# Cross-attention on eight cores: the last rows' keys as TensorE's first work, and values and keys through Wq ahead of the first batch

## The chip, the cores and the metric

The kernel runs on the 8 cores of one Trainium2 chip. Each core does four of the 32 batches by itself; the weights are repeated on every core. The metric is the device time of the slowest core in microseconds.

## The reference

For each batch, `x` is 128 x 320 and `ctx` is 128 x 192, of which the last four rows are set apart; 8 heads of width 40.

```
query = x @ Wq;  keyt = ctx[:124] @ Wk;  valt = ctx[:124] @ Wv
hs    = mha(query, keyt, valt)                                   # "A"
ca    = ctx[124:]                                                # the last four rows
ca_q1 = einsum('btc,th->bch', ca, Wq_ca)[:, indices, :]          # 128 rows
hs1   = mha(ca_q1, x, x)                                         # "B"
hs2   = mha(hs1 @ Wq, ca @ Wk_ca, ca @ Wv_ca)                    # "C"
out   = (hs + hs2) @ Wout + b_out + x
```

## The kernel before

Every engine has one list of instructions, written out by hand, and runs it in that order; semaphores link the lists. Large products run in a high and a low part (`_h`, `_l`): ScalarE rounds an operand to the high part, VectorE or GpSimd subtracts to get the low one, and TensorE sums three products.

Ahead of the batch loop TensorE runs 8 matmuls on a tile of zeros (`warm`), then `project_first_queries` (x of batch 0 times Wq in three chunks, each behind its weights), `project_keys` for batches 0 and 1 in two halves of ten matmuls, and `transpose_queries(0)` between the halves. In the loop, batch `b` goes through `scores_B`, `project_values`, `scores_A`, `transpose_maxima`, `shifted_scores_B`, `project_queries(b + 1)`, `transpose_scores_A`, `apply_probs_B`, `transpose_queries(b + 1)` and `scores_C`, with the second half of batch `b - 1` between them. In batch 0 stand three pieces of work that are done once: `last_rows(0)` and `last_rows(1)` (the four last rows of all batches times Wk_ca and Wv_ca, which VectorE masks by head into `k2blk` and `v2blk`), and `keys_behind_wq` (Wq transposed times `k2blk`, into `b_bank`, which ScalarE's `place_g` copies to `g`). `values_through_wout` follows at the end of batch 0.

`stack_queries(n)` splits the rows of `c_raw` into three bf16 parts on VectorE, for batch 0 (`n` = 0) ahead of the loop and for batches 1 to 3 (`n` = 1, 384 columns) within batch 0. `stack_keys(b)` writes `m_st`, from which `scores_B(b)` reads; it waits for `transpose_queries(b)`, and that for `place_key_parts(b)` on ScalarE, which waits for `low_key_part(b)` on VectorE.

All loads stand in SyncE's list, in the order in which they are issued: x of batch 0, Wq in three chunks, the context of batches 0 and 1, Wk, the constants, `c_raw`, Wv, the last rows and their weights, then the rest.

## Time and profile before

| | us |
|---|---|
| median of 3 runs | 74.34 (73.71 to 74.41) |
| the profiled execution | 74.45 |
| its span on the slowest core (core 1) | 72.6 |
| spans of the eight cores | 71.3 to 72.6 |
| PE busy | 64.2 (88%) |
| DVE busy | 50.8 (70%) |
| ACT busy | 41.2 (57%) |
| POOL busy | 26.9 (37%) |
| chain that ended last | PE 55%, DVE 21%, DMA 10% |

The span runs from the first instruction to the last on one core; the profiled execution took 1.85 us more than it. PE is TensorE, DVE VectorE, ACT ScalarE, POOL GpSimd, SP SyncE with its DMA issues. Busy times of engines overlap.

### The profile page before, as it was taken

The numbers are of one execution on the slowest core, as the hardware profiler recorded it, in microseconds if no ns is written. First come the engines' busy times: TensorE is split into PE (matmuls) and PEld (weight loads), VectorE is DVE, ScalarE is ACT, GpSimd is POOL, SyncE is SP. The second block draws the span as 40 slices with busy tenths as digits, with TensorE's granted clock in tenths as the row PEclk, the third lists the DMA queues.
The fourth block names the chain that finished last, engine by engine and source line by source line (L and its number), as shares of the span: only waits on it lengthen the run. The fifth ranks groups of instructions, "written<-read, shape, count | busy, mean of one in ns | idle before, by whom it ended". The sixth has DMA issues, their size and how long they took to land.

```text
span 72.6 us, 1731 instructions; the slowest of 8 cores (71.3 to 72.6 us)
## 1 busy us (share of the span) xinstructions
PE 64.2 (88%) x620; PEld 53.6 (74%) x620; DVE 50.8 (70%) x142; ACT 41.2 (57%) x97; POOL 26.9 (37%) x47
## 2 busy tenths in 40 slices
PE   4978636999999999899999999999999998996940
PEld 1325216998899998798977998978997996893720
DVE  3063249375769998409999833999957899799950
ACT  5252448535093858997359973439990477823100
POOL 5995000000647210288490476354066466000000
PEclk9999999999999999999999999999999999999996
DMA  0968999999982000005162002000003000000023
GB/s 5 234 143 260 286 240 241 259 288 295 384 320 78 5 0 0 0 0 179 29 170 86 0 0 99 0 0 0 0 0 98 6 0 0 0 9 0 0 74 107
DMA packets 4608, 7.07 MB, mean 97 GB/s; under 512 B 840, under 2 KB 3016, under 8 KB 4600
## 3 DMA queue, kind: packets, MB, share of 16 engines
q1 hardware_dynamic: 4600, 6.96, 33.4%
q8 instruction: 5, 0.08, 0.5%
q14 instruction: 3, 0.02, 0.2%
HBM read 5.98 MB, written 0.98 MB: 96 GB/s over the span
## 4 chain that ended last, share of the span: by engine, by line
PE 55%; DVE 21%; DMA 10%; issue 4%; SPq 3%; ACT 2%; DVEq 0%
DMA wk<-in_wk 10%; PE s_bank L636 6%; PE r L473 5%; PE t_bank L645 4%; PE r L537 4%; DVE maxA L1047 4%; PE a_bank L661 4%; PE b_bank L614 3%; PE r L474 3%; PE b_bank L606 3%; DVE shift L1080 3%; PE a_bank L548 2%; PE s_bank L575 2%; SPq L340 2%; PE r L476 2%
## 5 line engine op out<-in xcount | busy, mean ns | idle before, releaser
L445 POOL TENSOR_TENSOR p_lo<-pA,p_hi 124x512 f16<-124x512 f32 x6 | 7.0, 1165 | 11.6 <-ACT p_hi L856 10.6
L1047 DVE TENSOR_REDUCE maxB<-s_bank 128x4 f32<-128x512 f32 x8 | 5.3, 679 | 2.2 <-PE s_bank L575 2.1
L419 POOL TENSOR_TENSOR x_l<-xT,x_h 128x256 fp32r<-128x256 f32 x3 | 2.2, 732 | 11.8 <-ACT x_h L793 11.6
L1047 DVE TENSOR_REDUCE maxA<-s_bank 128x4 f32<-128x496 f32 x8 | 5.3, 664 | 1.0 <-PE s_bank L636 1.0
L636 PE MATMUL s_bank<-kT,qT 64*128 64x124 f32 x64 | 5.7, 284 | 0.0
L848 ACT ACTIVATE pB<-t_bank 128x512 f32<-128x512 f32 x8 | 4.3, 592 | 2.0 <-PE t_bank L593 2.0
L1080 DVE TENSOR_TENSOR shift<-s_bank,maxA 128x496 f32<-128x496 f32 x8 | 5.4, 670 | 0.0
L645 PE MATMUL t_bank<-ident,shift 128*124 128x128 f32 x32 | 4.9, 276 | 0.3 <-DVE shift L1080 0.3
L636 PEld LDWEIGHTS s_bank<-kT,qT 64*128 64x128 f32 x64 | 4.8, 187 | 0.3 <-issue 0.2
L1025 DVE SCALAR_TENSOR_TENSOR m_st<-r,const 128x512 bf16<-128x512 f32 x4 | 3.0, 751 | 2.9 <-PE r L537 2.8
L853 ACT ACTIVATE pA<-t_bank 124x512 f32<-124x512 f32 x8 | 4.7, 592 | 0.3 <-PE t_bank L645 0.3
L856 ACT ACTIVATE p_hi<-t_bank 124x512 f16<-124x512 f32 x8 | 4.8, 597 | 0.0
L432 POOL TENSOR_TENSOR v_lo<-v_res,v_mid 124x320 bf16<-124x320 f32 x4 | 3.1, 772 | 3.9 <-ACT v_mid L793 3.9
L711 PE MATMUL s_bank<-warm 128*128 128x512 bf16 x8 | 3.6, 631 | 1.0 <-DVE warm L974 1.0
L429 POOL TENSOR_TENSOR v_res<-v_nat,v_hi 124x320 f32<-124x320 f32 x4 | 3.1, 769 | 3.7 <-ACT v_nat L793 3.6
L661 PE MATMUL a_bank<-v_hi,p_hi 124*128 124x41 bf16 x32 | 4.4, 182 | 0.0
L606 PE MATMUL b_bank<-pB,x 128*64 128x128 f32 x64 | 4.4, 278 | 0.0
L661 PE MATMUL a_bank<-v_mid,p_lo 124*128 124x41 bf16 x32 | 4.4, 181 | 0.0
L661 PE MATMUL a_bank<-v_hi,p_lo 124*128 124x41 bf16 x32 | 4.4, 180 | 0.0
L661 PE MATMUL a_bank<-v_lo,p_hi 124*128 124x41 bf16 x32 | 4.4, 180 | 0.0
L661 PE MATMUL a_bank<-v_mid,p_hi 124*128 124x41 bf16 x32 | 4.4, 180 | 0.0
L645 PEld LDWEIGHTS t_bank<-ident,shift 128*124 128x124 f32 x32 | 3.6, 139 | 0.6 <-DVE shift L1080 0.5
(192 smaller groups left out, 214.7 us busy)
## 6 DMA issues: line engine op xcount, KB each, us to landing
x<-in_x SPq DMA_DIRECT2D x4, 256.0 KB, 9.6
xT<-in_xT SPq DMA_DIRECT2D x4, 192.0 KB, 8.3
out<-y SPq DMA_DIRECT2D x4, 160.0 KB, 1.9
wq<-in_wq SPq DMA_DIRECT2D x3, 176.0 KB, 4.3
cT<-in_cT SPq DMA_DIRECT2D x2, 256.0 KB, 7.8
wqT<-in_wqT SPq DMA_DIRECT2D x1, 512.0 KB, 7.2
wout<-in_wout SPq DMA_DIRECT2D x1, 480.0 KB, 9.4
vw<-vw_parts SPq DMA_DIRECT2D x3, 160.0 KB, 3.1
```

Source lines behind the costliest of these rows:

```text
L445: g.tensor_tensor(m.p_lo[0:SE, u, :, :], m.pA[0:SE, u, :, :], m.p_hi[0:SE, u, :, :], ALU.subtract).then_inc(s.p_split, 1)
L473: mm(dst, act_h(k), w_h[:, k, :], start=(k == 0), stop=False)
L606: last = mm(m.b_bank[slot_rows(u), ch * S:(ch + 1) * S], m.x[:, b, 2 * ch + u, :], m.pB[:, u, ch, :], start=True, stop=True)
L636: last = mm(m.s_bank[u][:, ch * SE:(ch + 1) * SE], m.qT[slot_rows(u), b % 2, ch, :], m.kT[slot_rows(u), b // 2, ch, at:at + SE], start=Tru ...
L645: last = nc.tensor.transpose(m.t_bank[u][0:SE, ch * S:(ch + 1) * S], m.shift[:, u, ch, :], m.ident[:, :])
L661: last = mm(m.a_bank[:, h * (D + 1):(h + 1) * (D + 1)], p[0:SE, u, ch, :], val[0:SE, b % 2, h, :], start=(n == 0), stop=(n == len(pairs) - 1))
L711: mm(m.s_bank[0][:, :], m.warm[:, :], m.warm[:, 0:1].to_broadcast([128, 512]), start=True, stop=True)
L848: nc.scalar.activation(m.pB[:, u, :, :], blocks(m.t_bank[u], S, PAIRS), ACT.Exp).then_inc(s.expB_made, 1)
L853: nc.scalar.activation(m.pA[0:SE, u, :, :], blocks(m.t_bank[u], SE, PAIRS), ACT.Exp).then_inc(s.expA_made, 1)
L856: nc.scalar.activation(m.p_hi[0:SE, u, :, :], blocks(m.t_bank[u], SE, PAIRS), ACT.Exp).then_inc(s.p_hi_made, 1)
L1047: v.tensor_reduce(dst, scores, AX.X, ALU.max).then_inc(sem, 1)
L1080: v.tensor_tensor(m.shift[:, u, :, :], scores_of_A(u), over(m.maxA[:, u, :], SE), ALU.subtract).then_inc(s.shifted, 1)
```

## The change

- **Loads.** SyncE issues the last rows (`caT`) and Wk_ca (`wkca`) first, 252 KB ahead of x and Wq; Wv_ca and the transposed Wq (880 KB) now stand ahead of the context, Wk and Wv. The constants, the last mask and `c_raw` are issued by ScalarE, ahead of its first activation.
- **TensorE.** The warm-up is 18 matmuls of 256 columns instead of 8 of 512. `last_rows(0)` follows it, then the first queries with 3 and 4 more warm-up matmuls between the chunks, `last_rows(1)`, the transposes, 3 warm-up matmuls, and `scores_B(0)`. `keys_behind_wq`, both halves of `project_keys(0)`, the maxima, the values and the shifted scores follow, and only then `scores_A(0)`.
- **GpSimd** takes the split of `c_raw` for batches 1 to 3 (`stack_later_queries`, six instructions instead of VectorE's four), the low parts of the first context and those of Wv.
- **VectorE** takes the rounding of the first context, masks `k2blk` between the second and third low parts of Wq and `v2blk` ahead of `scores_A(0)`, and makes the low parts of Wk within batch 0 and those of Wout behind `low_key_part(1)`.
- **ScalarE** runs `place_g` ahead of the keys' copies, and rounds Wout and `v2blk` behind `exp_B(0, 1)`.

```diff
-WARM_UP = 8
+WARM_UP, WARM_COLS = 18, 256
+WARM_BEFORE_CHUNK, WARM_BEFORE_SCORES = (3, 4), 3
@@ block.sync
+            sp.dma_start(m.caT[:], caT).then_inc(s.ca_loaded, 16)
+            sp.dma_start(m.wkca[:], wkca).then_inc(s.ca_loaded, 16)
             sp.dma_start(m.xT[:, 0, :, :], xT[0]).then_inc(s.xT_loaded[0], 16)
             for k in range(NX):
                 sp.dma_start(m.wq[:, k, :], wq[:, k, :]).then_inc(s.wq_loaded[k], 16)
+            sp.dma_start(m.wvca[:], wvca).then_inc(s.wvca_loaded, 16)
+            sp.dma_start(m.wqT[:, 0:NX - 1, :], wqT[:, 0:NX - 1, :]).then_inc(s.wqT_loaded, 16)
+            sp.dma_start(m.wqT[SLOT:128, NX - 1, :], wqT[0:SLOT, NX - 1, :]).then_inc(s.wqT_loaded, 16)
             sp.dma_start(m.cT[:, 0, :, :], cT[0]).then_inc(s.cT_loaded[0], 16)
             sp.dma_start(m.wk[:, :, :], wk).then_inc(s.wk_loaded, 16)
...
@@ block.gpsimd
+            stack_later_queries()
+            split_context(0)
+            split_value_weights()
             split_x(1)
@@ block.tensor
+                    if k > 0:
+                        keep_warm(WARM_BEFORE_CHUNK[k - 1])
                     pe.wait_ge(s.wq_rounded, k + 1)
...
+            keep_warm(WARM_UP)
+            last_rows(0, m.wkca, m.a_bank)
             project_first_queries()
...
+            last_rows(1, m.wvca, m.r1)
             pe.wait_ge(s.ident_made, 1)
             transpose_queries(0)
-            project_keys(0, 1, m.t_bank[1])
+            keep_warm(WARM_BEFORE_SCORES)
...
                 scores_B(b)
                 if b == 0:
-                    last_rows(0, m.wkca, m.a_bank)
+                    keys_behind_wq()
...
+                    project_keys(0, 0, m.t_bank[0])
+                    pe.wait_ge(s.wk_split, 4)
+                    project_keys(0, 1, m.t_bank[1])
+                    transpose_maxima(b)
                 project_values(b)
...
+                else:
+                    shifted_scores_B(b)
                 scores_A(b, range(2))
@@ block.scalar
+            act.dma_start(m.const[:, :], const).then_inc(s.const_loaded, 16)
...
+                act.dma_start(m.c_raw[at:at + NM * T, :, :], c_rows).then_inc(s.c_loaded, 16)
             act.wait_ge(s.p3_zeroed, 1)
@@ block.vector
+            stack_first_queries()
+            mask_last_rows(0, m.a_bank, m.k2blk)
+            low_part(m.wq, m.wq_h, m.wq_l, NX, s.wq_rounded, s.wq_split, SCALE, range(NX - 1, NX))
...
-                    stack_queries(1)
+                    key_residue(b + 1)
                     low_v2()
-                    key_residue(b + 1)
+                    low_key_part(b + 1)
                     low_weights(m.wout, m.wout_h, m.wout_l, NX, s.wout_rounded, s.wout_split, slice(SLOT, 128))
-                    low_key_part(b + 1)
```

`keep_warm(n)` runs `n` matmuls of zeros into `s_bank[0]`. In the rows below `r` is a PSUM bank for queries, values and transposes.

TensorE before, from `scores_B(0)` to `keys_behind_wq`, just ahead of `project_queries(1)`:

```order
L575 MATMUL s_bank<-m_st,c_st 128x512 x2
L548 MATMUL a_bank<-caT,wkca 128x16 x6
L473 MATMUL r<-wv_h,c_h 124x320
L474 MATMUL r<-wv_l,c_h 124x320
L476 MATMUL r<-wv_h,c_l 124x320
L473 MATMUL r<-wv_h,c_h 124x320
L474 MATMUL r<-wv_l,c_h 124x320
L636 MATMUL s_bank<-kT,qT 128x124 x8
L582 MATMUL b_bank<-ident_bf,max_parts 128x128
L548 MATMUL r<-caT,wvca 128x16 x6
L593 MATMUL t_bank<-c_full,m_st 128x128 x8
L559 MATMUL b_bank<-k2blk,wqT 128x128 x12
```

TensorE after, from the four warm-up matmuls ahead of the third chunk of the first queries to the start of `project_keys(0, 0)`:

```order
L497 MATMUL s_bank<-warm 128x256 x4
L530 MATMUL r<-wq_h,x_h 128x352
L535 MATMUL r<-wq_l,x_h 128x352
L581 MATMUL r<-caT,wvca 128x16 x6
L569 MATMUL r<-ident,q_nat 128x128 x4
L497 MATMUL s_bank<-warm 128x256 x3
L607 MATMUL s_bank<-m_st,c_st 128x512 x2
L591 MATMUL b_bank<-k2blk,wqT 128x128 x12
L558 MATMUL t_bank<-c_h,wk_h 128x256
L559 MATMUL t_bank<-c_h,wk_l 128x256
L560 MATMUL t_bank<-c_l,wk_h 128x256
```

Both `last_rows` and `keys_behind_wq` have left the stretch between `scores_B(0)` and `project_queries(1)` for the front; `project_keys(0)` has come behind them.

VectorE before, from the last shift of batch 0's scores A to the low part of `v2blk`:

```order
L1080 TENSOR_TENSOR shift<-s_bank,maxA 128x496
L1040 TENSOR_TENSOR v2blk<-r,const 128x128 x2
L1040 TENSOR_TENSOR v2blk<-r,last_mask 128x128
L1237 COPY g<-const 128x32
L1002 CAST c_hi<-c_raw 128x384
L1004 SCALAR_TENSOR_TENSOR c_res<-c_hi,const,c_raw 128x384
L1007 CAST c_mid<-c_res 128x384
L1009 SCALAR_TENSOR_TENSOR c_st<-c_mid,const,c_res 128x384
L1179 TENSOR_TENSOR v_l<-v2blk,v_h 128x256
L1181 TENSOR_TENSOR v_h<-v2blk,v_h 64x128
```

VectorE after, from `fill_queries(0)` to `stack_keys(1)`:

```order
L1107 TENSOR_TENSOR c_full<-b_bank,c_st 128x128
L1085 TENSOR_REDUCE maxA<-s_bank 128x4
L1118 TENSOR_TENSOR shift<-s_bank,maxA 128x496
L1085 TENSOR_REDUCE maxA<-s_bank 128x4
L1118 TENSOR_TENSOR shift<-s_bank,maxA 128x496
L1052 TENSOR_TENSOR m_res<-r,m_parts 128x32
L1211 TENSOR_TENSOR v_l<-v2blk,v_h 128x256
L1213 TENSOR_TENSOR v_h<-v2blk,v_h 64x128
L1057 TENSOR_TENSOR m_parts<-m_res,m_parts 128x8x4
L1219 SCALAR_TENSOR_TENSOR wout_l<-wout,wout_h 128x640
L1219 SCALAR_TENSOR_TENSOR wout_l<-wout,wout_h 64x320
L1063 SCALAR_TENSOR_TENSOR m_st<-r,const 128x512
```

The masks and the split of `c_raw` are gone from behind the last shift, and the key parts (`m_parts`) stand ahead of the low parts of Wout.

VectorE after, ahead of the first batch, from the first two low parts of Wq to `stack_keys(0)`:

```order
L1030 SCALAR_TENSOR_TENSOR wq_l<-wq,wq_h 128x352 x2
L1040 CAST c_hi<-c_raw 128x128
L1042 SCALAR_TENSOR_TENSOR c_res<-c_hi,const,c_raw 128x128
L1045 CAST c_mid<-c_res 128x128
L1047 SCALAR_TENSOR_TENSOR c_st<-c_mid,const,c_res 128x128
L1078 TENSOR_TENSOR k2blk<-a_bank,const 128x128 x2
L1078 TENSOR_TENSOR k2blk<-a_bank,last_mask 128x128
L1030 SCALAR_TENSOR_TENSOR wq_l<-wq,wq_h 64x352
L1052 TENSOR_TENSOR m_res<-r,m_parts 128x32
L1057 TENSOR_TENSOR m_parts<-m_res,m_parts 128x8x4
L1063 SCALAR_TENSOR_TENSOR m_st<-r,const 128x512
```

The third low part of Wq, on which the end of the first queries waits, stands behind four instructions of the split and three of the mask.

## Rows read from the trace of the kernel before

**Rows 1.** Chain that ended last, core 1: start, length, what.

```profile
3.05 7.29 DMA wk<-in_wk
...
12.29 0.21 PE t_bank L528
...
19.45 1.14 PE s_bank L636 x16
...
23.23 0.67 DVE v2blk L1040 x3
...
25.93 0.62 DVE c_st L1009
...
27.43 0.73 DVE wout_l L1187
...
28.19 0.49 DVE wout_l L1187
...
32.53 0.32 PE s_bank L575 x2
...
43.50 0.11 PE r L528
```

**Rows 2.** A stretch of core 1: length, busy by engine (instructions), granted clock, DMA share, GB/s.

```profile
32.46:55.00 22.54, 22.54 (x271) 19.68 (x270) 18.28 (x53) 15.90 (x41) 11.78 (x15) 1.00 0.16 45
```

**Rows 3.** Timeline, core 1, ScalarE: start, length, engine, instruction, idle before and releaser.

```profile
7.89 0.50 ACT L793 ACTIVATE wq_h<-wq 128x352 fp32r<-128x352 f32 x1 [1.42 <-DMA wq<-in_wq]
8.75 0.63 ACT L793 ACTIVATE c_h<-cT 128x512 fp32r<-128x512 f32 x1 [0.36 <-DMA cT<-in_cT]
...
11.11 0.23 ACT L793 ACTIVATE m_parts<-r 128x96 bf16<-128x96 f32 x1
...
12.15 0.36 ACT L793 ACTIVATE q_nat<-m_parts 128x192 f32<-128x192 bf16 x1
...
20.08 0.63 ACT L793 ACTIVATE c_h<-cT 128x512 fp32r<-128x512 f32 x1 [2.17 <-DMA cT<-in_cT]
```

**Rows 4.** Timeline, core 1, VectorE and TensorE at the first batch.

```profile
14.89 0.75 DVE L1025 SCALAR_TENSOR_TENSOR m_st<-r,const 128x512 bf16<-128x512 f32 x1 [1.59 <-PE r L537]
...
17.12 1.51 PE L548 MATMUL a_bank<-caT,wkca 96*128 96x16 f32 x12
18.48 0.39 PE L473 MATMUL r<-wv_h,c_h 128*124 128x320 f32 x1
...
22.27 2.94 PE L559 MATMUL b_bank<-k2blk,wqT 128*128 128x128 f32 x24
```

**Rows 5.** Stretches of core 4, columns as in group 2.

```profile
7.00:8.00 1.00, 0.53 (x2) 0.19 (x1) 0.35 (x1) 0.50 (x1) 0.00 (x0) 1.00 0.56 172
9.00:11.00 2.00, 0.00 (x0) 0.00 (x0) 1.11 (x4) 1.57 (x4) 0.00 (x0) 0.50 1.02 270
15.00:16.00 1.00, 1.00 (x9) 1.00 (x8) 1.00 (x3) 0.46 (x1) 0.00 (x0) 0.84 1.12 305
```

**Rows 6.** Timeline, core 1: VectorE, and GpSimd beside it.

```profile
6.09 0.36 POOL L451 MEMSET wout_l<- 64x320 f32 x1
...
24.95 0.95 DVE L1007 CAST c_mid<-c_res 128x384 bf16<-128x384 f32 x1
...
24.90 0.78 POOL L432 TENSOR_TENSOR v_lo<-v_res,v_mid 124x320 bf16<-124x320 f32 x1 [1.64 <-ACT v_mid L793]
...
59.46 1.68 POOL L439 TENSOR_TENSOR xb<-x,bias 128x320 f32<-128x320 f32 x2
...
59.61 0.77 DVE L1133 TENSOR_TENSOR sh<-s,max 128x32 f32<-128x32 f32 x1
...
66.01 0.18 DVE L1133 TENSOR_TENSOR sh<-s,max 128x32 f32<-128x32 f32 x1
```

**Rows 7.** GpSimd's groups by shape: count, busy us, mean ns, idle before.

```profile
L445 POOL TENSOR_TENSOR p_lo<-pA,p_hi 124x512 f16<-124x512 f32 x6 | 7.0, 1165 | 11.6 <-ACT p_hi L856 10.6 <-POOL p_lo L445 1.0
...
L388 POOL CAST ident_bf<-ident 128x128 bf16<-128x128 f32 x1 | 0.3, 289 | 0.1
```

More of the change, by code:

```diff
@@ L468, in _, with keep_warm @@
             mm = nc.tensor.matmul
+            def keep_warm(n):
+                for _ in range(n):
+                    mm(m.s_bank[0][:, 0:WARM_COLS], m.warm[:, :], m.warm[:, 0:1].to_broadcast([128, WARM_COLS]),
+                       start=True, stop=True)
             def split_chain(dst, act_h, act_l, w_h, w_l, n, chunks):
@@ L709, in _ @@
             pe.wait_ge(s.warm_zeroed, 1)
-            for _ in range(WARM_UP):
-                mm(m.s_bank[0][:, :], m.warm[:, :], m.warm[:, 0:1].to_broadcast([128, 512]), start=True, stop=True)
+            keep_warm(WARM_UP)
+            last_rows(0, m.wkca, m.a_bank)
             project_first_queries()
-            pe.wait_ge(s.wk_zeroed, 4)
-            pe.wait_ge(s.wk_split, 2)
-            project_keys(0, 0, m.t_bank[0])
-            pe.wait_ge(s.wk_split, 4)
+            last_rows(1, m.wvca, m.r1)
             pe.wait_ge(s.ident_made, 1)
             transpose_queries(0)
-            project_keys(0, 1, m.t_bank[1])
+            keep_warm(WARM_BEFORE_SCORES)
             pe.wait_ge(s.ident_bf_made, 1)
@@ L843, in copy_queries, with place_g @@
                 copy(m.qT[:, b % 2, :, :], blocks(m.r0, 128, PAIRS), s.qT_copied)
+            def place_g():
+                act.wait_ge(s.g_made, 1)
+                act.wait_ge(s.g_zeroed, 1)
+                for u in range(2):
+                    copy(m.g[slot_rows(u), :, :, u, 0:HT].rearrange("p b c n -> p c b n"),
+                         m.b_bank[slot_rows(u), :].rearrange("p (c b n) -> p c b n", c=PAIRS, b=B),
+                         s.g_placed, scale=SCALE)
             def exp_B(b, u):
```

159 lines of the change are left out of this document (81 added, 78 removed).

## The prediction, made before the changed kernel had run

> **What bounds the kernel now.** I read the spans first, then the chain of waits, then the timeline of core 1 up to 33 us. The slowest core has a span of 72.6 us in an execution of 74.45, so 1.85 us lie around it; the sum is made against 74.45, which is 0.1 above the median of 74.34. In the chain [rows 1] the reader should see three stretches. Up to 10.3 us it is a load, Wk. From there TensorE works through the keys of batches 0 and 1 at a spacing of 0.21 us for 256 columns, which is the 1.2 GHz level; the same matmul later in the kernel is spaced 0.11 us, the 2.4 GHz level [rows 1]. The scores A of batch 0 start at 19.45, and from then on VectorE holds the chain: its masks begin at 23.23, the split of `c_raw` ends at 26.55 (25.93 and 0.62), the low parts of Wout take 0.73 and 0.49, and `scores_B(1)` starts at 32.53. From there to 55 us TensorE is busy all of 22.54 us [rows 2], with work that the change leaves as it is. So the change is worth what it moves the start of `scores_B(1)`, and I work out that one time.
>
> **Loads.** Landings are read from ScalarE's waits [rows 3]: Wq's third chunk, 720 KB into the list, is rounded at 7.89; the first context, 976 KB, at 8.75; the second context, 4090 KB, at 20.08. Wk (1296 KB) landed at 10.34 [rows 1]. Now 252 KB of the last rows and 116 KB from ScalarE's list (constants and `c_raw`) share the way. The second chunk of Wq comes to 912 KB, so about 8.4 by the first two of these; the third to 1088 KB, between 8.75 and 10.34, about 9.2; Wk to 2544 KB, by the line from 10.34 to 20.08 about 14.7, 4.4 us later than before.
>
> **The first queries.** The low part of Wq's second chunk ends near 9.5 (landing 8.4, ScalarE 0.5, VectorE 0.5, which is about ScalarE's time for the same chunk). Then VectorE has, in its new order, the split for batch 0 (1.2 us, half of the 2.5 us that 384 columns took [rows 1], as the instructions have a fixed part), three masks (0.7) and the third low part (0.5): 11.9, and with the last matmul 12.2. From there the steps are those of before: the key parts started at 11.11 and their placing ended at 12.51 [rows 3], 1.4 us; transposes 0.5 at the high level; so `m_st` starts at 14.1 instead of 14.89 [rows 4]. `last_rows(1)`, some 1.4 us at the high level before (17.12 to 18.48) [rows 4], runs from 12.2 to 13.6 and just fits beside the placing.
>
> **Up to the scores A.** `m_st` takes 0.75, so `scores_B(0)` starts at 14.9. TensorE then has 0.35 of scores, 2.7 for `keys_behind_wq` (24 parts, 22.27 to 24.95, [rows 4]), twenty key matmuls at 0.115 (2.3), and 0.9 for values and the transposed maxima (18.48 to 19.45, [rows 4, 1]). That is 21.15; the shifted scores wait for ScalarE's copy of the second half of the keys, 0.3 more. Scores A start at 21.45, **2.0 us later** than before. Wk at 14.7 and its low parts, which VectorE reaches at 17 behind the two maxima, are in time for the keys at 17.95, with 0 to 0.5 us to spare.
>
> **Behind the scores A.** Before, 3.78 us passed from their start to the first mask. `c_full` (0.2) is now ahead of them: **-0.2**. The masks and the split, from 23.23 to 26.55, are gone from behind the last shift: **-3.3**. Wout's low parts, 0.73 and 0.49, come behind the key parts, where TensorE still has transposes to do: **-1.2**. What hides them is `transpose_queries(1)` and `transpose_scores_A(0, 1)`, 1.1 us; without that cover they cost 0.1 to 0.2 again. The sum so far is 2.0 - 0.2 - 3.3 - 1.2 = -2.7 us: `scores_B(1)` at 29.8, and 71.75 for the kernel.
>
> **What GpSimd's new work costs.** It gets six instructions of 384 columns. Two have two inputs: between 0.78 for 320 columns [rows 6] and 1.17 for 512 [rows 7], so 0.9 each; four have one, from 0.29 for 128 columns [rows 7], taken as 0.5 each. That is 3.8 us, from 6.45, when its memsets end [rows 6], to about 10.3; nothing waits for their result before `scores_B(1)`. But VectorE may. A cast of 384 columns took 0.95 us beside GpSimd's `v_lo`, and ended 0.22 us after it; and `sh`, 32 columns from two inputs in SBUF, took 0.77 us when it began 0.15 us after GpSimd's two `xb` and 0.18 us at 66.01, when GpSimd had nothing left to do [rows 6]. So such an instruction of VectorE stands still until GpSimd's ends. The low parts of Wq and the split for batch 0 are of this kind, and they are on the path. The bounds are 0 (they never meet) and 3.8 (all of GpSimd's work goes ahead of them). 3.0 us of GpSimd's 3.8 fit ahead of VectorE's split at 9.5, less some 0.3 in which it waits itself; I take **+1.1**. The Trainium skill says the same in SBUF — State Buffer, SBUF: two separate sides: the pair of ports that VectorE and GpSimd share is an exclusive lock, held for a whole instruction, and VectorE needs it in its fast modes or with two SBUF inputs. By that rule the trace agrees (0.77 against 0.18 us); a sum that ignored it would be 71.75, one with it is 72.85.
>
> **Edits that I cost at nothing.** ScalarE's four DMA issues stand ahead of its table load; at half a microsecond each, more than such an issue takes in SyncE's list, they end with the load and its test before 4.6, and x, now 444 KB into the list, does not land earlier than about 5; without that cover every rounding would start later by the difference. VectorE rounds the first context (about 0.6 us) behind `m_st`, while TensorE has `keys_behind_wq`, and GpSimd's two low parts of it (0.7 each by [rows 6]) end near 16.7, ahead of the keys at 17.95. The low parts of Wv on GpSimd end near 18.3, and the values need them at 20.3. ScalarE's Wout and `v2blk` (1.6 us) follow `exp_B(0, 1)` and end near 24.9, when the second shift ends.
>
> **The clock.** Before, core 4 had its first chunks of queries at the high level (1.00 from 7 to 8 us), fell to a granted 0.50 while it waited for Wk with TensorE idle from 9 to 11, and came back within 15 to 16, in the midst of its keys [rows 5]. On core 1 the column reads 1.00 but the spacing says 1.2 GHz until 16.4. After the change TensorE starts real work at 4.8 instead of 5, with warm-up matmuls between the chunks, but it idles from about 10.2 to 11.9, waiting for the third low part. I take the high level from `last_rows(1)` on; a short fall costs nothing if the level is back by 12.2.
>
> **The forecast** is 74.45 - 2.7 + 1.1 = **72.9 us**, -1.6; its own range is 72.0 to 73.7.
>
> **Rivals.**
>
> *No meeting on the port.* GpSimd's split is over, or falls into VectorE's idle time between the chunks of Wq. For it: ScalarE, and VectorE behind it, sat idle between those chunks before, 1.42 us ahead of the third [rows 3]. Against: 3.8 us do not fit from 6.45 to 9.5. It gives 71.8.
>
> *The clock falls for a short time.* It is low when `last_rows(1)` begins and back before the scores. `last_rows(1)` takes 2.9 instead of 1.44, and it stands ahead of the transposes (0.85 against 0.5): +1.8 on the forecast is 74.7, less what TensorE's wait for `m_st` gives back when the port has held up VectorE, about 0.5: 74.2, no change.
>
> *The clock is still low behind `scores_B(0)`: slower than before.* The idle stretch ahead of the third chunk takes it down, as the wait for Wk did on core 4, and the slowest core is the one on which it comes back last. Besides the 1.3 us above, `keys_behind_wq` runs at twice its spacing: up to 2.7 more. With half of it, +2.6 on the forecast is 75.5. It makes the change a loss as soon as more than three of those 24 matmuls run at the low level (1.6 - 1.3 is 0.3, each costs 0.11). For it: core 4 fell although it had worked at 7 to 8 us [rows 5]. Against: in the new order only some 1.7 us are idle, not 2 to 3.
>
> *The change does not bring its work forward.* Wk lands after 17.5, as 1.9 us of loads stand ahead of it that were behind. The keys then set the scores A as before; with 1 us more the time is 73.9.
>
> **How the numbers follow.** Forecast 0.42, no meeting 0.12, short fall 0.18, long fall 0.22, late Wk 0.06. Within 1% (73.7 to 75.2), about what a measurement of this kernel can tell from no change, lie the short fall and the late Wk, and the long fall's lower end. Faster: 0.42 + 0.12 and some of the late Wk and the short fall, 0.57. Slower 0.20, the same 0.23. The range reaches from 71.4, a little under the first rival for the fixed parts that I have rounded up, to 75.4, into the long fall.
>
> **What would show it.** Right: `scores_B(0)` near 16 and scores A near 22.5 (both with the 1.1), `scores_B(1)` near 31; VectorE's split for batch 0 above 1.2 us with GpSimd's instructions between its own; matmuls of 256 columns spaced 0.11 from the first key on; no mask behind the last shift. Wrong: a spacing of 0.21 in `keys_behind_wq`'s neighbourhood, an idle TensorE in front of `project_keys(0, 0)` that ends with Wk, or VectorE's low parts of Wk (two SBUF inputs, beside GpSimd's low parts of Wv) arriving later than TensorE. A loss behind 33 us that the start of `scores_B(1)` does not show would refute the frame of the whole sum.

## The result, and the profile after

| | before | after |
|---|---|---|
| median | 74.38 us (73.71 to 74.45, 4 runs) | 78.23 us (78.06 to 78.57, 4 runs) |
| ratio | | 1.055 (1.046 to 1.064): slower |
| profiled execution | 74.45 us | 78.57 us |
| span of its slowest core | 72.6 us (core 1) | 76.7 us (core 2) |
| `scores_B(1)` there | 32.5 us | 36.6 us |

I had forecast 72.9 us, and a range of 71.4 to 75.4. The kernel became 3.9 us slower.

The chain of waits of core 2 after (start, time, what), against [rows 1]:

```profile
2.59 7.06 DMA wq<-in_wq
...
10.90 1.05 DVE c_res L1042
...
14.55 2.37 PE r L581 x12
16.93 0.95 PE r L569 x4
17.90 0.76 DVE m_st L1063
...
19.40 4.91 PE b_bank L591 x24
...
27.82 0.99 PE s_bank L670 x16
```

The load at its head is now Wq, no longer Wk. Scores A (L670) start at 27.82 instead of 19.45. From there to `scores_B(1)` it is 8.8 us instead of 13.1: the chain has no mask and no split there any more, as forecast. Behind `scores_B(1)` TensorE is as busy as it was [rows 2]; before, 40.1 us of the span lay behind its start, and now 40.1 (76.7 less 36.6). So all of the loss arises ahead of scores A. But TensorE had been nearly full there before the change too, which the prediction did not read from its trace. The row gives the length, then the busy time of TensorE, its weight loads, VectorE, ScalarE and GpSimd, from the start of scores A to `scores_B(1)` on core 1:

```profile
19.45:32.46 13.01, 12.73 (x124) 12.05 (x124) 8.99 (x21) 9.69 (x23) 4.75 (x6) 1.00 0.19 71
```

TensorE was busy for 12.73 of the 13.01 us; what the change took from it in that stretch was 4.2 us of `last_rows(1)` and `keys_behind_wq`, and some 0.4 of maxima and shifted scores.

Core 2 there, first ScalarE's timeline (start, time, engine, line, operation, what; idle time before it), against [rows 3]:

```profile
6.63 0.52 ACT L828 ACTIVATE x_h<-xT 128x384 fp32r<-128x384 f32 x1 [2.19 <-DMA xT<-in_xT]
7.85 0.50 ACT L828 ACTIVATE wq_h<-wq 128x352 fp32r<-128x352 f32 x1 [0.70 <-DMA wq<-in_wq]
9.67 1.10 ACT L828 ACTIVATE wq_h<-wq 128x352 fp32r<-128x352 f32 x2 [1.32 <-DMA wq<-in_wq]
```

then VectorE's:

```profile
10.90 1.04 DVE L1042 SCALAR_TENSOR_TENSOR c_res<-c_hi,const,c_raw 128x128 f32<-128x128 bf16 x1
...
12.47 0.35 DVE L1047 SCALAR_TENSOR_TENSOR c_st<-c_mid,const,c_res 128x128 bf16<-128x128 bf16 x1
...
13.33 0.51 DVE L1030 SCALAR_TENSOR_TENSOR wq_l<-wq,wq_h 64x352 fp32r<-64x352 f32 x1
```

GpSimd's, against [rows 6, 7]:

```profile
8.85 0.51 POOL L425 CAST c_hi<-c_raw 128x384 bf16<-128x384 f32 x1 [2.17 <-issue]
9.46 1.25 POOL L427 TENSOR_SCALAR c_res<-c_hi,const 128x384 f32<-128x384 bf16 x1
10.79 1.00 POOL L430 TENSOR_TENSOR c_res<-c_res,c_raw 128x384 f32<-128x384 f32 x1
...
12.45 1.39 POOL L435 TENSOR_SCALAR c_st<-c_mid,const 128x384 bf16<-128x384 bf16 x1
13.93 0.92 POOL L438 TENSOR_TENSOR c_st<-c_st,c_res 128x384 bf16<-128x384 bf16 x1
```

and TensorE's, against [rows 4]:

```profile
13.89 0.66 PE L535 MATMUL r<-wq_l,x_h 128*128 128x352 f32 x1 [1.25 <-DVE wq_l L1030]
14.35 2.58 PE L581 MATMUL r<-caT,wvca 96*128 96x16 f32 x12
16.77 1.09 PE L569 MATMUL r<-ident,q_nat 128*128 128x128 f32 x4
...
19.33 4.98 PE L591 MATMUL b_bank<-k2blk,wqT 128*128 128x128 f32 x24
```

Three things are to be seen. The second and third chunk of Wq are rounded back to back at 9.67; before, the third was at 7.89. VectorE's `c_res` starts 0.11 us after a two-input instruction of GpSimd (10.79 to 11.79), takes 1.04 us instead of 0.35 and ends behind it. And `last_rows(1)` takes 2.58 us, the transposes 1.09 and `keys_behind_wq` 4.98, where 1.4, 0.63 and 2.94 are their times at the high level of 2.4 GHz.

Against the forecast (with the 1.1 us for the port) that makes, stage by stage: the last product of the first queries 0.9 us late (13.89 for 13.0), the way to `m_st` 1.8 us longer (4.0 for 2.2), from there to scores A 2.6 us longer (9.9 for 7.3), and 0.4 us behind them. The sum is 5.7 us, the whole miss of the profiled execution (78.57 for 72.9).

### The profile page after: what moved, and what is told of

Read it like the earlier page. It is cut to its first block, busy times and chain, and to the rows that moved or that the text cites. A ratio compares the mean times of both kernels' runs of the same rounds, so it can differ in the third digit from the quotient of the medians.

```text
span 76.7 us, 1774 instructions; the slowest of 8 cores (74.5 to 76.7 us)
## 1 busy us (share of the span) xinstructions
PE 68.8 (90%) x640; PEld 58.6 (76%) x640; DVE 50.4 (66%) x135; ACT 40.2 (52%) x96; POOL 36.0 (47%) x57
## 4 chain that ended last, share of the span: by engine, by line
PE 50%; DVE 24%; DMA 9%; ACT 6%; issue 4%; SPq 2%
DMA wq<-in_wq 9%; PE b_bank L591 6%; PE s_bank L670 4%; PE r L503 4%; DVE maxA L1085 3%; DVE shift L1118 3%; PE t_bank L679 3%; PE r L581 3%; PE r L569 3%; PE b_bank L640 3%; PE r L504 2%; PE b_bank L648 2%; ACT p_hi L900 2%; PE a_bank L695 2%; PE s_bank L607 2%
## 5 line engine op out<-in xcount | busy, mean ns | idle before, releaser
L497 PE MATMUL s_bank<-warm 128*128 128x256 bf16 x28 | 6.8, 421 | 1.0 <-DVE warm L1012 1.0
L497 PEld LDWEIGHTS s_bank<-warm 128*128 128x128 bf16 x28 | 3.8, 148 | 2.7 <-DVE warm L1012 1.0
L670 PE MATMUL s_bank<-kT,qT 64*128 64x124 f32 x64 | 5.7, 282 | 0.0
L405 POOL TENSOR_TENSOR c_l<-cT,c_h 128x256 fp32r<-128x256 f32 x2 | 1.5, 728 | 8.3 <-DVE c_h L1229 4.3
L591 PEld LDWEIGHTS b_bank<-k2blk,wqT 128*128 128x128 f32 x24 | 4.8, 309 | 0.4 <-issue 0.4
L591 PE MATMUL b_bank<-k2blk,wqT 128*128 128x128 f32 x24 | 5.0, 399 | 0.0
L670 PEld LDWEIGHTS s_bank<-kT,qT 64*128 64x128 f32 x64 | 4.9, 187 | 0.1
```

Source lines behind the costliest of these rows:

```text
L497: mm(m.s_bank[0][:, 0:WARM_COLS], m.warm[:, :], m.warm[:, 0:1].to_broadcast([128, WARM_COLS]), start=True, stop=True)
L591: last = mm(m.b_bank[:, ch * 128:(ch + 1) * 128], m.wqT[:, j, ch * 128:(ch + 1) * 128], m.k2blk[:, j, :], start=(j == 0), stop=(j == NX - 1))
L670: last = mm(m.s_bank[u][:, ch * SE:(ch + 1) * SE], m.qT[slot_rows(u), b % 2, ch, :], m.kT[slot_rows(u), b // 2, ch, at:at + SE], start=Tru ...
```

## Experiments

Each is given against the kernel before on the same chip; that ran at 74.5 to 74.9 us. The predictions under each were written before it ran.

**One part of the change in the kernel before.** *Its loads alone* (`b_loads`):

```diff
+            sp.dma_start(m.caT[:], caT).then_inc(s.ca_loaded, 16)
+            sp.dma_start(m.wkca[:], wkca).then_inc(s.ca_loaded, 16)
             sp.dma_start(m.xT[:, 0, :, :], xT[0]).then_inc(s.xT_loaded[0], 16)
...
+            sp.dma_start(m.wvca[:], wvca).then_inc(s.ca_loaded, 16)
+            sp.dma_start(m.wqT[:, 0:NX - 1, :], wqT[:, 0:NX - 1, :]).then_inc(s.wqT_loaded, 16)
             sp.dma_start(m.cT[:, 0, :, :], cT[0]).then_inc(s.cT_loaded[0], 16)
...
@@ block.scalar
+            act.dma_start(m.const[:, :], const).then_inc(s.const_loaded, 16)
```

> The kernel before with the order of loads of the change alone: the last rows and Wk_ca ahead of x and Wq, Wv_ca and the transposed Wq ahead of the context, the constants, the last mask and the rows of c_raw issued by ScalarE. No instruction of TensorE, VectorE or GpSimd moves. Theory: this is the part of the loss that comes from loads. x is rounded near 6.2 us instead of 3.6 and Wq's third chunk near 9.7 instead of 7.9; and Wk, 2.5 MB instead of 1.3 MB into the list, lands 4 to 5 us later, and here its keys stand ahead of the transposes, so scores_B(1) comes 3 to 4.5 us later: 77.5 to 79 us. If the keys did not wait for Wk, only the 1.5 to 2 us of x and Wq would show: 76. Rival, that the loads are hidden by the low level of the clock, under which TensorE works through the same keys anyway: under 75.

79.67 us, ratio 1.066 (1.059 to 1.074). The timeline of core 6, ScalarE and then TensorE:

```profile
6.89 0.52 ACT L787 ACTIVATE x_h<-xT 128x384 fp32r<-128x384 f32 x1 [2.46 <-DMA xT<-in_xT]
...
14.44 0.83 ACT L787 ACTIVATE wk_h<-wk 128x320 fp32r<-128x320 f32 x2 [0.51 <-DMA wk<-in_wk]
```

```profile
10.74 0.49 PE L497 MATMUL r<-wq_l,x_h 128*128 128x352 f32 x1
15.59 0.55 PE L520 MATMUL t_bank<-c_h,wk_h 128*128 128x256 f32 x1 [4.35 <-DVE wk_l L1175]
```

x is late here as in the changed kernel, and TensorE waits 4.35 us for Wk, which landed at 14.4; I had forecast 14.7 for the changed kernel. So the new order of loads costs the old order of work 5 us. The new order of work hides the landing of Wk, but not x and Wq.

*Wout's low parts behind the key parts* (`b_wout`), and with them *GpSimd's split of `c_raw`* (`b_pool_wout2`; `b_pool_wout` is the same kernel, for which I had forecast 71 to 72 us, and gave 0.998, 0.995 to 1.002; one of its ten executions took 300.8 us, for a reason that no run shows, and is not in the ratio). In `b_wout` `stack_queries(1)` stays where it is:

```diff
@@ block.gpsimd
+            stack_later_queries()
@@ block.vector
-                    stack_queries(1)
                     low_v2()
                     key_residue(b + 1)
-                    low_weights(m.wout, m.wout_h, m.wout_l, NX, s.wout_rounded, s.wout_split, slice(SLOT, 128))
                     low_key_part(b + 1)
+                    low_weights(m.wout, m.wout_h, m.wout_l, NX, s.wout_rounded, s.wout_split, slice(SLOT, 128))
```

> The kernel before with one move: VectorE makes the low parts of Wout behind the key parts of batch 1 instead of ahead of them. By my sum this takes 1.2 us from the chain, and transposes hide it: 73.1 to 73.5. If the values through Wout wait for the low parts instead, the gain is under 0.4 us.

> The kernel before with GpSimd's split of c_raw for batches 1 to 3 and Wout's low parts behind the key parts, once more, for a profile. It ran at 74.5, no faster than before. If the sum for the stretch behind the scores A of batch 0 is right, that stretch is shorter by 2.5 to 3.7 us, and as much has been lost ahead of it, where GpSimd's six instructions lie beside VectorE's low parts of Wk. If the sum is wrong, the stretch is as long as before and something else ends last in it.

`b_wout`: 74.4 us, 0.993 (0.989 to 0.997). `b_pool_wout2`: 74.9 us, 0.999 (0.996 to 1.003). Together they take 3.7 us (2.5 and 1.2, [rows 1]) from VectorE's chain, and that gives next to nothing: both stay short of their forecasts. The chain of `b_pool_wout2`, core 4, says why:

```profile
19.85 1.09 PE s_bank L660 x16
...
21.10 1.30 PE r L572 x12
...
22.74 2.88 PE b_bank L583 x24
25.61 0.16 PE r L497
```

It is TensorE from end to end: `last_rows(1)` (L572) and `keys_behind_wq` (L583) had been running beside VectorE's masks and split, with 0.3 us to spare (12.73 of 13.01 us, above). From scores A to `scores_B(1)` it is 12.7 us here instead of 13.0 to 13.1, and TensorE is busy for all of them. VectorE and TensorE were both the bound. To gain anything, the change had to move both, and so it moved 4.2 us of TensorE's work to the front, where loads and the low level of the clock are.

**One part of the changed kernel undone or moved.**

*More matmuls of zeros* (`a_warm`):

```diff
-WARM_UP, WARM_COLS = 18, 256
-WARM_BEFORE_CHUNK, WARM_BEFORE_SCORES = (3, 4), 3
+WARM_UP, WARM_COLS = 22, 256
+WARM_BEFORE_CHUNK, WARM_BEFORE_SCORES = (6, 8), 3
...
+                    if k == NX - 1:
+                        keep_warm(14)
                     pe.wait_ge(s.wq_split, k + 1)
...
             last_rows(0, m.wkca, m.a_bank)
+            keep_warm(6)
```

> The changed kernel with more warm-up matmuls: 22 at the start instead of 18, 6 behind the last rows' keys, 6 and 8 instead of 3 and 4 between the chunks, 14 ahead of the last low product of the first queries. If the low clock level in the last rows' values, the transposes and the keys behind Wq is what costs (4.0 us of the 6.4 by which the scores A of batch 0 are late against my sum), the time falls by 2 to 4 us, to 74 to 76, and the keys behind Wq are spaced 0.115 us on every core. If the late loads and the shared port are the cause, it stays at 78.

77.82 us, 1.041 (1.033 to 1.049): not the 74 to 76 that I had forecast, but within 0.4 us of what I had given for the late loads and the port. Yet the level was high: `last_rows(1)` took 1.41 us on all cores, `keys_behind_wq` 2.94 on five and 4.27 to 4.57 on three. `scores_B(1)` came at 34.2 to 35.6 us, and the last product of the first queries started at 13.5 to 15.5 us, behind more zeros, instead of 13.1 to 14.6. Core 0, TensorE, VectorE and GpSimd, shows what takes the place of the low level:

```profile
17.93 2.95 PE L593 MATMUL b_bank<-k2blk,wqT 128*128 128x128 f32 x24
21.63 0.36 PE L560 MATMUL t_bank<-c_h,wk_h 128*128 128x256 f32 x1 [0.75 <-issue]
```

```profile
19.64 3.20 DVE L1209 SCALAR_TENSOR_TENSOR wk_l<-wk,wk_h 128x160 fp32r<-128x160 f32 x4
19.56 1.79 POOL L445 TENSOR_TENSOR wv_l<-wv,wv_h 128x320 fp32r<-128x320 f32 x2
```

Behind `keys_behind_wq` TensorE sits idle for 0.75 us. Its list waits there for two of the four low parts of Wk, which take VectorE 3.20 us beside GpSimd's low parts of Wv; beside an idle GpSimd they take 1.02 (`a_mend`, core 4). In the changed kernel they take 2.5 on every core. From the start of `keys_behind_wq` to scores A it is 7.3 to 7.4 us on six of its eight cores, whether those 24 matmuls take 3.4 us or 4.0, 7.4 on the five cores here where they take 2.94, and 8.3 on core 2. So of the 2.0 us that the low level adds to them on core 2 about 1.0 reaches scores A.

*The third low part of Wq ahead of split and masks* (`a_lowfirst`):

```diff
+            low_part(m.wq, m.wq_h, m.wq_l, NX, s.wq_rounded, s.wq_split, SCALE, range(NX - 1, NX))
             stack_first_queries()
             mask_last_rows(0, m.a_bank, m.k2blk)
-            low_part(m.wq, m.wq_h, m.wq_l, NX, s.wq_rounded, s.wq_split, SCALE, range(NX - 1, NX))
```

> The changed kernel with one move on VectorE: the third low part of Wq ahead of the split of c_raw for batch 0 and of the mask of the last rows' keys. If VectorE's new order in front of the first queries costs, the end of the first queries comes some 2.5 us earlier (from 14.5 to 12), and the time falls by 1 to 2.5 us, more if TensorE's idle stretch of 1.3 to 1.6 us in front of it was what kept the clock low. If the loads alone set that stretch, the time stays within 0.3 us of 78.2.

77.15 us, 1.039 (1.031 to 1.047), at the lower end of the forecast. `last_rows(1)` started at 12.5 to 13.7 us instead of 13.6 to 14.9.

*GpSimd's split behind its low parts of the second context* (`a_poollate`):

```diff
-            stack_later_queries()
             split_context(0)
...
             split_context(1)
+            stack_later_queries()
             split_values(0)
```

> The changed kernel with GpSimd's split of c_raw for batches 1 to 3 behind its low parts of the second context, off the stretch of the first queries. If GpSimd's instructions hold up VectorE on the shared port, VectorE's split for batch 0 takes 1.2 us again instead of 2.2 and the time falls by about 1 us. If not, it stays, or rises where the split now stands in front of the values' low parts.

84.18 us, 1.128 (1.120 to 1.136). The chain of core 4 went through the split:

```profile
27.48 0.51 POOL c_hi L425
...
32.49 0.92 POOL c_st L438
```

I had not counted that the values' parts stand behind it in GpSimd's list. It shows what the six instructions cost where nothing hides them, 5.9 us. The half of the forecast that was about the port came true: with GpSimd's split gone from beside it, VectorE's split for batch 0 takes 1.24 us on all eight cores, and the last product of the first queries starts at 12.1 to 12.9 us. On core 4:

```profile
10.21 0.35 DVE L1042 SCALAR_TENSOR_TENSOR c_res<-c_hi,const,c_raw 128x128 f32<-128x128 bf16 x1
```

*x and Wq first, and `last_rows(0)` behind the first queries* (`a_xfirst`), and *the constants and `c_raw` back in SyncE's list behind Wq* (`a_spconst`). The first is

```diff
-            last_rows(0, m.wkca, m.a_bank)
             project_first_queries()
+            last_rows(0, m.wkca, m.a_bank)
             last_rows(1, m.wvca, m.r1)
@@ block.sync
             for k in range(NX):
                 sp.dma_start(m.wq[:, k, :], wq[:, k, :]).then_inc(s.wq_loaded[k], 16)
+            sp.dma_start(m.caT[:], caT).then_inc(s.ca_loaded, 16)
+            sp.dma_start(m.wkca[:], wkca).then_inc(s.ca_loaded, 16)
```

with the low part first as above, and the second

```diff
@@ block.scalar
-            act.dma_start(m.const[:, :], const).then_inc(s.const_loaded, 16)
...
@@ block.sync
                 sp.dma_start(m.wq[:, k, :], wq[:, k, :]).then_inc(s.wq_loaded[k], 16)
+            sp.dma_start(m.const[:, :], const).then_inc(s.const_loaded, 16)
```

> The changed kernel with x and Wq loaded ahead of the last rows and Wk_ca, as before; so the last rows' keys run behind the first queries, VectorE makes the third low part of Wq ahead of its split, and masks the keys behind the key parts. Against the run with the low part moved alone (77.15 us): if the 252 KB ahead of x and Wq are what delays the first queries, x is rounded near 3.5 to 4.5 us instead of 6.6 and the time falls by 1.5 to 3 us more, to 74 to 75.5. If the constants in ScalarE's list do it, x still comes near 5 or later and the time stays above 76.

> The changed kernel with the constants, the last mask and c_raw issued by SyncE behind Wq instead of by ScalarE at the start. Everything else is as changed. If these small transfers in a list of their own take the way from the first loads (79 and 64 GB/s between 2 and 4 us, against 268 and 176 before), x is rounded 1 to 2 us earlier and the time falls by 1 to 2 us; c_raw then lands later, which may hold up VectorE's split. If the 252 KB of the last rows do it, x stays at 6.2 to 7.1 us and the time within 0.5 us of 78.2.

77.65 us, 1.029 (1.023 to 1.035), and 78.09 us, 1.040 (1.033 to 1.047). In `a_spconst` x was rounded at 5.4 to 6.5 us instead of 6.2 to 7.1, so the small loads of ScalarE's list account for the smaller part of its lateness, and the time did not follow. In `a_xfirst` x was rounded at 4.4, when ScalarE had its table load and the first small activation behind it, and so 0.8 to 1.1 us later than in the kernel before: its own DMA issues, which I had called hidden, were no longer so. `last_rows(0)` then stood on the path beside `last_rows(1)`, both at the low level (2.57 and 2.72 us on core 6).

*`last_rows(1)` behind `keys_behind_wq`* (`a_last1back`), and this with the edits of `a_warm`, `a_lowfirst` and `a_spconst` (`a_all`):

```diff
-            last_rows(1, m.wvca, m.r1)
             transpose_queries(0)
...
                     keys_behind_wq()
+                    last_rows(1, m.wvca, m.r1)
```

> The changed kernel with last_rows(1) put back behind keys_behind_wq, where its result is first needed by the masks ahead of scores A; all else as changed. Theory (TensorE's work in series at the low level): 2.6 us of matmuls leave the path from the first queries to the transposes on the cores at the low level; there ScalarE's placing of the key parts (1.4 us behind the queries) is next, so m_st starts about 1.2 us earlier, and not at all on the cores at the high level. Behind scores_B(0) TensorE then waited 0.75 us for the low parts of Wk, and last_rows(1) fills that, for 1.4 to 2.6 us: scores A stay within 0.7 us of where they were, and the time is 77.5 to 78.5. Rival: last_rows(1) was the main cost and the kernel gains its full 2.6 us: 75.6.

> The changed kernel with four mends together: constants and c_raw back in SyncE's list behind Wq, the third low part of Wq ahead of the split, more matmuls of zeros between the loads, and last_rows(1) behind keys_behind_wq. Singly the first three gave 0.1, 1.1 and 0.4 us. Theory: x about 0.7 us earlier, the low part 1.0 us, and the high level from the first transposes on; scores_B(1) at 32 to 33 us and the time 74.5 to 75.5, so that even without its mishaps the change ends where the kernel before stood, because TensorE's 4.2 us of last rows and keys through Wq are moved, not removed. Rival: the idea was sound and only its mishaps cost; then the predicted 72.9 comes back.

79.46 us, 1.062 (1.054 to 1.070), and 78.7 us, 1.050 (1.042 to 1.058). Both missed. Without `last_rows(1)` TensorE idled 1.56 us ahead of the transposes on core 0, where `keys_behind_wq` then took 5.49 us (3.4 to 4.8 on the others), and scores A stayed at 26.1 to 27.7 us. In `a_all` the zeros themselves stood on the path: with the low part early, the 14 ahead of the last low product had nothing left to hide them (core 3):

```profile
12.45 1.73 PE L504 MATMUL s_bank<-warm 128*128 128x256 bf16 x14
13.93 0.41 PE L544 MATMUL r<-wq_l,x_h 128*128 128x352 f32 x1
```

**The new order of work, but for both `last_rows`, with all loads mended** (`a_mend`): SyncE issues x and Wq, then the constants and `c_raw`, then the last rows and Wk_ca; the warm-up has 22 matmuls, with 3 and 3 between the chunks; the rest as changed.

```diff
+            project_first_queries()
+            keep_warm(12)
+            transpose_queries(0)
             last_rows(0, m.wkca, m.a_bank)
...
                     keys_behind_wq()
+                    last_rows(1, m.wvca, m.r1)
@@ block.vector
+            low_part(m.wq, ..., range(NX - 1, NX))
+            key_residue(0)
+            low_key_part(0)
             stack_first_queries()
+            stack_keys(0)
             mask_last_rows(0, m.a_bank, m.k2blk)
```

> The changed kernel with its order of work kept (keys through Wq, keys, values and shifted scores ahead of scores A) and its loads mended: x and Wq first, then the constants and c_raw from SyncE's list, then the last rows and Wk_ca. The third low part of Wq comes first on VectorE, the split of c_raw behind the key parts; last_rows(0) stands behind the transposes and last_rows(1) behind keys_behind_wq; 22 matmuls of zeros at the start, 3 and 3 between the chunks, 12 behind the queries. Theory (the loss came from the loads and what they drag along, the order itself is sound): x rounded near 4, queries done near 8.5, scores_B(0) near 12, keys_behind_wq from the landing of Wq transposed, near 13, the keys from 16.5 to 17.5, when Wk has landed and is split, scores A near 20.5, scores_B(1) 8.7 us later, near 29, and 71 to 72.5 us for the kernel. Rival (the order only moves TensorE's 4.2 us and Wk is late): scores A at 23 or later and 74 us or more. A spacing of 0.21 us in keys_behind_wq would put 2.4 us on either.

74.69 us (12 runs), 1.000 (0.996 to 1.004): all of the changed kernel's loss is gone, and nothing is gained. That is the time of the rival, not the 71 to 72.5 us of the theory, though scores A come at 21.1 to 24.2 us and not all behind 23. The windows of two of its cores (stretch, length, TensorE busy, granted clock, DMA share, GB/s):

```profile
core 0: us, PE busy (x), PEclk, DMA share, GB/s
...
12.00:14.00 2.00, 0.26 (x3) 0.70 0.97 285
14.00:16.00 2.00, 2.00 (x10) 0.50 1.03 301
```

```profile
core 4: us, PE busy (x), PEclk, DMA share, GB/s
...
12.00:14.00 2.00, 1.52 (x12) 1.00 1.02 332
14.00:16.00 2.00, 2.00 (x20) 1.00 0.85 253
```

and the matmuls of core 4:

```profile
12.71 0.39 PE L614 MATMUL s_bank<-m_st,c_st 64*128 64x512 bf16 x2
13.52 2.92 PE L598 MATMUL b_bank<-k2blk,wqT 128*128 128x128 f32 x24 [0.42 <-DVE k2blk L1078]
...
21.08 1.12 PE L677 MATMUL s_bank<-kT,qT 64*128 64x124 f32 x16
```

On core 4 the level stays high, scores A start at 21.1, `scores_B(1)` at 30.0, and the span is 70.2 us, which with the 1.85 us around it would be 72.1. On core 0 it falls at 13 us, the same 24 matmuls take 5.49, and the span is 73.3. In each of the 12 executions the slowest core had a mean granted clock under 0.98; so had most of the others.

*`last_rows(1)` in the wait ahead of `keys_behind_wq`* (`a_mend2`), and *six zeros more there* (`a_mend3`):

> The changed kernel with its mended loads and VectorE's mended order as in the run before, and last_rows(1) moved from behind keys_behind_wq into TensorE's wait ahead of it. Theory: the wait of 0.2 to 1.7 us for the transposed Wq is filled and 0.2 to 1.4 us of work gone from behind it, and the keys through Wq run at the high level on more cores (2.9 us instead of 4.5 to 5.5); scores_B(1) at 29 to 31 on most cores and 72.5 to 73.5 us for the kernel. Rival: the level falls all the same, because TensorE has its idle stretches ahead of the transposes; then keys_behind_wq stays at 4.5 us and the time at 74.

> As a_mend2, with six matmuls of zeros (into t_bank[0], which is free) between last_rows(1) and keys_behind_wq. Theory: they take 0.7 us, of which what is not filled by the wait for the transposed Wq is lost, 0 to 0.5; if they keep the level up, keys_behind_wq is 2.9 us on all cores and the time under that of a_mend2. Rival: no fewer cores fall, and it is 0.3 to 0.5 us slower than a_mend2.

74.9 us, 1.006 (1.002 to 1.010), and 75.29 us, 1.007 (1.001 to 1.013). In `a_mend2` core 0 kept the level and had a span of 69.8 us; the six with `keys_behind_wq` at 5.0 to 5.5 us had 72.3 to 73.2. Its core 4, on which it fell:

```profile
core 4: us, PE busy (x), PEclk, DMA share, GB/s
...
12.00:14.00 2.00, 1.60 (x9) 0.74 0.95 273
14.00:16.00 2.00, 2.00 (x10) 0.50 0.99 295
16.00:18.00 2.00, 2.00 (x11) 0.50 1.04 368
```

The rivals of both runs held: the fall does not hang on that wait. TensorE had been idle for 0.72 us ahead of `scores_B(0)`, at 12.40, and for 0.22 ahead of the transposes.

**Matmuls of zeros in the kernel before**, with Wout moved (`b_wout_warm`: 3, 3 and, behind the first queries, 14; `b_wout_warm8`: 2, 2 and 8) and without it (`b_warm`: 3, 3 and 14). All three start with 9 warm-up matmuls instead of 8:

```diff
                 for k in range(NX):
+                    if k > 0:
+                        keep_warm(3)
                     pe.wait_ge(s.wq_rounded, k + 1)
...
             project_first_queries()
+            keep_warm(14)
             pe.wait_ge(s.wk_zeroed, 4)
```

> The kernel before, with Wout's low parts behind those of the keys, and with matmuls of zeros where TensorE waits: 3 of 256 columns ahead of the second and of the third chunk of the first queries, 14 behind the queries while Wk is under way. Theory: up to the start of scores_B(1) the kernel is bound by TensorE's own work, whose first part runs at the low level (the ten matmuls of the first key half took 0.21 us each until about 16 us, and 0.11 behind that). If the matmuls of zeros keep TensorE's granted clock up, the twenty key matmuls ahead of scores_B(0) are 0.1 us each shorter, scores_B(0) starts 1.5 to 2 us earlier, and with TensorE the bound all of it arrives at scores_B(1): 31.0 us instead of 32.8, and 72.5 to 73.0 us for the kernel against 74.4 for the move of Wout alone. Rival, loads: the first queries and Wk are the bound, and the zeros stand in front of work that is ready; then 0 to 0.5 us slower. Rival, VectorE: with TensorE faster, VectorE's chain of masks and split behind scores A (3.3 us) sets scores_B(1) again, and only half of the gain arrives.

> The kernel before with the move of Wout's low parts and fewer matmuls of zeros: 2 ahead of the second and third chunk, 8 behind the first queries (14 in the run before). Theory: about 0.9 us of zeros behind the queries leave 1 us more of idle time ahead of the first key half; where the level has not fallen by then, nothing is lost and scores_B(1) is at 29 to 31 as with 14; 72.3 to 73. Rival: the level falls in that gap on most cores as in the kernel before (key matmuls at 0.21 us) and the time is 74.0, that of the move of Wout alone. For the late falls (at 17 us on one or two cores, in two of four executions with 14 zeros): if the zeros cause them, fewer of them bring fewer such executions, and the highest time comes down from 76.7.

> The kernel before with the matmuls of zeros alone (3, 3 and 14), Wout's low parts left ahead of the key parts. Theory: TensorE is 1.5 to 2 us earlier at scores_B(0), scores A come as much earlier, and VectorE's chain of masks, split and Wout behind them (from 19.45 to 32.5 us, 13.1 us) starts earlier by the same: all the gain arrives, 72.5 to 73. Rival: VectorE, with c_raw, the constants and the wait for loads, does not follow, and it gains under 0.7 us.

`b_wout_warm` took 72.3 and 72.5 us in two executions, ratio 0.971 (0.965 to 0.978), and 76.7 in two others, which the ratio leaves out. In these, one or two cores have a mean granted clock of 0.93 and spans of 74 to 75 us, beside 69 to 71 on the rest. `b_wout_warm8` did so in six of eight executions (73.7 and 73.8 us in the other two) and `b_warm` in three of four (73.6 in the other); neither has a ratio. In `b_wout_warm` `scores_B(0)` came at 13.4 to 14.8 us instead of 15.6 to 16.8, and `keys_behind_wq` took 2.94 on seven cores: the zeros gain 2 us, and the core that falls later loses more than that again. Core 1 of `b_warm`:

```profile
15.00:17.00 2.00, 2.00 (x17) 1.00 1.03 290
17.00:19.00 2.00, 2.00 (x18) 0.53 1.03 341
...
21.00:25.00 4.00, 4.00 (x25) 0.50 0.27 96
```

TensorE was busy all of the two microseconds ahead of that fall. Over all executions the medians are 74.6, 76.1 and 76.1 us, so by them none of the three beats the kernel before; only `b_wout` did, by 0.7%, too little to be called faster. The late falls came with the zeros: in 11 of 16 executions of the three kernels, and in none of the 24 executions of the kernel before on the same two chips, had a core a span above 73.5 us. The ratio 0.971 is what `b_wout_warm` reaches where no core falls late.

## Why the prediction was wrong, point by point

**The frame** was right: the start of `scores_B(1)` carried the whole result (36.6 of 76.7 us, as 32.5 of 72.6), in every kernel here: the rest behind it was 40.0 to 40.3 us on the cores that I read.

**Behind the scores A** the size was nearly right: -4.3 us (13.1 to 8.8) for the -4.7 of the three terms. The 0.4 that is missing is the port again, in a place where I had not looked: `v_l` of VectorE took 0.96 us at 31.48, where GpSimd's `v_lo` ran from 31.38 to 32.16, and 0.42 before. The account was only half of it, and that it held is partly luck. I had read VectorE alone as holding the chain from 19.45 on, when TensorE had 0.28 us of slack. `b_pool_wout2` shows that VectorE's 3.7 us alone bring 0.3; the rest came because the same change took 4.6 us from TensorE in that stretch, which stands in no term of my sum.

**Loads: the first step that failed.** "The second chunk of Wq comes to 912 KB, so about 8.4": it was rounded at 9.67, with the third. I had put the new 252 KB into a line through landings of 8 us and later. But the first transfers did not move at the rate of the later ones. Core 2 after:

```profile
2.00:3.00 1.00, 1.00 (x7) 0.72 (x5) 0.00 (x0) 0.06 (x1) 0.89 (x3) 1.00 1.06 79
3.00:4.00 1.00, 1.00 (x7) 0.69 (x6) 0.00 (x0) 1.00 (x1) 0.89 (x5) 1.00 0.48 64
```

79 and 64 GB/s, where core 1 before moved 268 and 176 in the same two stretches. The first of them is like that on all cores, 78 to 113 GB/s against 264 to 311; the second is low on core 2 and reaches 222 on others, with 117 to 185 before. So it is not a rate of the first microseconds as such, but goes with what was loaded in them (no run parts the shape of the new loads from their place); x was rounded at 6.2 to 7.1 us instead of 3.4 to 3.6. This step's own size in the sum for core 2 is 1.2 us; Wk's landing, in whose lateness I had seen the danger, was forecast right and was hidden.

**What GpSimd's new work costs** was right in kind, and in size by luck: +1.0 us for VectorE's split (2.2 us instead of 1.2) for the +1.1. I had reckoned that 3.0 us of GpSimd's work would be over by then, and that VectorE would wait for what was left of it. But the work took 5.6 us and not 3.8, since a TENSOR_SCALAR of 384 columns took 1.25 and 1.39 us where I had put 0.5, and it began at 8.9 and not at 6.45, so that at 10.64, when VectorE came to its split, 4.1 us of it were still to come; by my reckoning VectorE would have lost about that. It lost 0.69 us on `c_res` and 0.24 on `c_mid`, one meeting at a time. The Trainium skill (SBUF — State Buffer, SBUF: two separate sides) has the shared ports as an exclusive lock, held for a whole instruction, that VectorE needs for two SBUF inputs. The trace agrees where GpSimd ran a TENSOR_TENSOR or a cast (`c_res` 1.04 us here, 0.35 in `b_loads` and in `a_poollate`). It differs beside GpSimd's TENSOR_SCALAR: VectorE's `c_st` (12.47, 0.35 us) and its third low part of Wq (13.33, 0.51 us), both with two SBUF inputs, lie within the one of 12.45 to 13.84 and took no longer than alone (0.35 and 0.52 before). Here the measurement decides.

**Wk's low parts: a term that I had too small.** From the start of `keys_behind_wq` to scores A I had 6.2 us (2.7, 2.3, 0.9 and 0.3). On core 2 it took 8.3, and at least 7.3 on every core, with GpSimd's low parts of Wv beside VectorE's low parts of Wk: the four took 2.5 us, and 1.1 before. I had named this among the signs of being wrong and put no price on it. It is worth about 1.1 us, and hides behind the low level on core 2.

**The clock: the step that was largest.** "I take the high level from `last_rows(1)` on". It was low there on six of eight cores and in `keys_behind_wq`, at least in part, on all of them (3.4 to 5.0 us instead of 2.9). By the rows of core 2 that is 1.2 us in `last_rows(1)` (0.4 of it would have been waiting for ScalarE's placing anyway, which ended at 16.0), 0.5 in the transposes, 0.2 in `scores_B(0)` and 2.0 in the keys, of which about 1.0 counts: some 2.5 us of the 5.7. This is an estimate; the run that brought the level back on most cores, `a_warm`, gained 0.4 us, as its zeros came at a price and Wk's low parts set the keys. And cores 0 and 4 of the changed kernel had `last_rows(1)` at the high level (1.41 us) and still had spans of 74.5 and 75.0 us, against 71.3 to 72.6 before. So the low level is not the whole of the loss on any account.

The outcome is the rival "the clock is still low behind `scores_B(0)`: slower than before", but I priced it at 75.5 us and gave it 0.22. I had taken half of the matmuls at the low level and had added nothing for loads that were late as well. Its mechanism, a fall in the idle stretch ahead of the third chunk, is not what the trace has. Matmuls of 352 columns in the first queries were 0.29 us apart on all cores, against 0.16 at the high level, so TensorE was at the low level before it waited for the third low part. On four cores it had fallen in a wait of 1.5 to 2.7 us ahead of the first chunk, which the late x and Wq had made. Core 6:

```profile
6.00:7.00 1.00, 0.84 (x8) 0.74 (x7) 0.23 (x1) 0.52 (x1) 0.60 (x2) 1.00 0.92 187
7.00:8.00 1.00, 0.00 (x0) 0.00 (x0) 0.49 (x2) 0.30 (x1) 0.00 (x0) 0.57 0.80 204
```

On cores 0, 2, 4 and 7 it was low from the start: `last_rows(0)` took 2.6 to 2.7 us there, and 1.4 to 1.5 on the others. Cores 0 and 4 came back in the wait for the third low part and fell again at 16 to 18 us. I had counted against a long fall that TensorE would idle for only 1.7 us. `a_mend2` and `b_warm` show falls with less idle time and with none. So a short idle stretch is no evidence that the level holds.

**What the change was worth** I had seen only on VectorE's side. With loads and port mended, a core that keeps its level has a span of 70.1 to 70.2 us in `a_mend`, against 71.3 to 72.6 on the eight cores before; those that fall have 71.0 to 73.3 and gain little or nothing. Before the change the low level lay in TensorE's wait for Wk and in key matmuls of batch 0 [rows 5]; in the new order there is no such wait, and the fall, when it comes, meets the 4.2 us of moved work. How much of the changed kernel's loss is loads and how much clock can't be parted cleanly, since in `a_mend` earlier loads and VectorE's order also brought `last_rows` and the transposes to the high level (1.41 and 0.63 us). What makes a core fall at 12 to 17 us stays open.

## What to carry to other kernels

When a chain of waits names one engine, take its work away on paper and read what a second engine does in the same stretch: here 3.7 us of VectorE's work had 0.3 us of slack under it. Work moved to the front of a kernel is to be priced at the low level of TensorE's clock, what is put ahead of the first loads at more than its bytes (252 KB made x 2.6 us late and more), and work given to GpSimd at every two-input instruction of VectorE that it will meet. And where time is that of the slowest of eight cores, a gain that one core in eight loses is no gain.
